# Keeping the attention output of eight chunks in a scratch tensor and adding it at the end

## The chip, the cores and the metric

The kernel runs on one core of a Trainium2 chip. The metric is the device time of one execution in microseconds (us), median over runs. TensorE (PE) does matmuls, VectorE (DVE), ScalarE (ACT) and GpSimd (POOL) elementwise work; SP issues most of the DMAs, GpSimd the indirect and the accumulating ones.

## The reference

One layer on x of shape (4, 2048, 256), f32: a layer norm, then a gated linear attention and a mixture of experts side by side, and their sum with the residual.

```python
xn = _layernorm(x)
# attention: q, k (8 heads of 128), v (8 heads of 64), alpha = sigmoid((xn@Wg+bg)/16)
state = at[..., None, None] * state + kt[..., None] * vt[:, :, None, :]
out_t = jnp.einsum('bhk,bhkv->bhv', qt, state)
attn = (outs * sigmoid(xn @ Wog)) @ Wo
# experts: 64, 8 per token, from 4 of 8 groups, at most 256 tokens each
y = einsum(silu(einsum(buf, w_gate)) * einsum(buf, w_up), w_down)
out = zeros.at[token].add(y_slots * w_slot)
x = x + attn + out
```

## The kernel before

The sequence is cut into C = 16 chunks of 128 positions; one chunk holds those positions of all four batches, so an activation tile of it is 128 partitions by 4 x 256 f32, 512 KB. A step handles one chunk of the attention on all engines, in an order written out by hand, and some other work beside it. Steps 0 to 4 are "norm" steps (layer norm and router), step 5 counts, step 6 makes the expert lists, steps 7 to 14 (E0 = 7 to E1 - 1) are "experts" steps with eight experts each, and step 15 is "last", attention alone. The output projection of chunk c-1 is done in step c: out_proj on TensorE into a PSUM bank, `projected` on VectorE from it into `res`, four pieces (one per batch) that each count `wo_cp` up by one, so that `wo_cp` = 4c says that chunk c-1 is complete in `res`.

Where the result of chunk c-1 goes depends on the step. For chunks 0 to 5 (DIRECT = 6) `projected` adds the residual from `addend` and SP stores `res` to the DRAM tensor `acc` (store_res). The rows of `acc` for chunks 6 to 15 are filled with x by SP in step 1 instead (`init_acc`). The experts' outputs are scattered with addition into `acc` by indirect DMAs of GpSimd, two per expert (`scatter`), after two gathers of the token rows two experts on (`gather`). In the eight experts steps `projected` only copies the bank to `res`, and GpSimd adds `res` to `acc` with an accumulating DMA (add_attention), between two scatters; it waits for the scatters before it, and the next scatter waits for it (`att_added`). Accumulating DMAs of the same rows must not overlap.

After the last expert SP waits for all scatters and gathers, loads rows of chunk 14 to `addend` and of chunk 15 to `addend_end`, and copies chunks 0 to 13 from `acc` to the output, DRAM to DRAM, in one DMA per batch (copy_out). Between them it issues load_carry(C-1, 2) and load_carry(C-1, 3), which wait on TensorE's outputs of the last step (`oi_ps`). Chunks 14 and 15 are finished on VectorE and stored from SBUF. In a step of the loop SP's order is load_decay(c, 3), load_carry(c, 1), next_expert(c, 0), load_carry(c, 2), load_xs(c+1), load_decay(c+1, 0), next_expert(c, 1), and so on; next_expert(c, j) waits for y_ps of expert j and loads the three weight tiles of expert j+2. A DMA queue issues in order: an issue that waits holds all that is behind it.

`arena` is one SBUF tile of 5120 words per partition that successive phases use for their own views; the views of phase 3 (xg, wgu, wde, sg, yb) are the experts'.

Of the kernel before, what the change touches and what calls it, by code (L numbers as in the profile page):

```python
# [5 lines left out]
F32 = mybir.dt.float32  # L6
# [7 lines left out]
ALU = mybir.AluOpType  # L14
# [4 lines left out]
P = 128  # L19
B, S, D = 4, 2048, 256  # L20
# [27 lines left out]
E0 = S_SLOTS + 1  # L48
E1 = E0 + E // STEP_E
DIRECT = E0 - 1  # L50
N_CONSTS = 10
EB = 4

# [16 lines left out]
def build(nc, x_in, Wq, Wk, Wv, Wo, Wg, bg, Wog, gate_w, gate_bias, w_gate, w_up, w_down, out):  # L70
    with ExitStack() as ctx:
# [3 lines left out]
        def sem(name):  # L75
            return ctx.enter_context(nc.semaphore(name))
# [3 lines left out]
        table = nc.dram_tensor("table", (ROWS, XW), F32).ap()  # L80
        decay_dram = nc.dram_tensor("decay_dram", (C, 2, H * B, P), F32).ap()
        acc = nc.dram_tensor("acc", (ROWS, D), F32).ap()

        bank = [ctx.enter_context(nc.psum_tensor(f"bank{i}", [P, 512], F32)) for i in range(8)]

# [44 lines left out]
        def view(phase, shape, dt=F32):  # L130

            words = 1
            for n in shape[1:]:
                words *= n
            lo = used.get(phase, 0)
            used[phase] = lo + words
            assert used[phase] <= ARENA, phase
            a = arena[0:shape[0], lo:lo + words]
            if dt is not F32:
                a = a.bitcast(dt)  # L140
            if len(shape) == 3:
                a = a.rearrange("p (a b) -> p a b", a=shape[1])
            if len(shape) == 4:
                a = a.rearrange("p (a b c) -> p a b c", a=shape[1], b=shape[2])
            return a
# [74 lines left out]
        yb = view(3, [P, 2, NHALF, D])  # L220


        addend_end = xs[:, :, :].rearrange("p k n -> p (k n)").rearrange("p (b d) -> p b d", b=B)
        res_end = qT[:, :, :].rearrange("p u n -> p (u n)").rearrange("p (b d) -> p b d", b=B)

# [54 lines left out]
            sem("xg_ps"), sem("xg_cp"), sem("gu_ps"), sem("sg_ready"), sem("hs_ready"), sem("h_ready"), sem("y_ps"),  # L280
            sem("y_cp"))

        add_in, res_out, copied, end_out = sem("add_in"), sem("res_out"), sem("copied"), sem("end_out")
        att_added = sem("att_added")

        def wait_apart(eng, semaphore, value):

            if not isinstance(value, int):
                value = eng.snap(eng.to_reg(value))
            eng.wait_ge(consts, N_CONSTS)  # L290
            eng.wait_ge(semaphore, value)
# [20 lines left out]
        def _(sp):  # L312
# [29 lines left out]
            def load_carry(c, p):  # L342

                sp.wait_ge(oi_ps, 4 * c + p - 1)
                src = decay_dram[c][1, 2 * B * p:2 * B * (p + 1), :].rearrange("(a r) t -> a (r t)", a=1)
                sp.dma_start(carry[:, p % 2].rearrange("p u b t -> p (u b t)"),
                             src.broadcast_to([P, 2 * BP])).then_inc(carry_in[p % 2], 16)
# [7 lines left out]
            def load_addend(c, src):  # L355

                if not isinstance(c, int) or c > 1:
                    wait_apart(sp, wo_cp, 4 * (c - 1))
                if not isinstance(c, int) or 1 < c <= E0:
                    wait_apart(sp, res_out, 16 * (c - 1))  # L360
                sp.dma_start(addend[:, :, :], src).then_inc(add_in, 16)

# [4 lines left out]
            def next_expert(c, j):  # L367
                e = (c - E0) * STEP_E + j
                sp.wait_ge(y_ps, e + 1)
                load_expert(e + 2, j % 2)  # L370

            def step(c, kind, more=True):
                first = isinstance(c, int) and c == 0
                ends = 8 if not isinstance(c, int) else 6
                load_decay(c, 3)
                if not first:
                    load_carry(c, 1)
                if kind == "norm":
                    norm_io(STEP_N * c + 1, more=True)
                if kind in ("norm", "lists") and not first:  # L380
                    store_res(c, acc_tiles[c - 1])
                if kind == "experts":
                    next_expert(c, 0)
                if not first:
                    load_carry(c, 2)
                load_xs(c + 1)
                load_decay(c + 1, 0)
                if kind == "norm":
                    norm_io(STEP_N * c + 2, more=True)
                if kind == "experts":  # L390
                    next_expert(c, 1)
                    next_expert(c, 2)
                if not first:
                    load_carry(c, 3)
                load_decay(c + 1, 1)
                if kind == "norm" or kind == "lists" and c < S_SLOTS:
                    load_addend(c + 1, x_tiles[c])
                if kind == "experts":
                    next_expert(c, 3)
                    next_expert(c, 4)  # L400
                if first:
                    sp.wait_ge(w_split, 5)
                load_carry(c + 1, 0)
                load_decay(c + 1, 2)
                if kind == "norm":
                    norm_io(STEP_N * c + 3, more)
                if kind == "experts":
                    for j in range(5, ends):
                        next_expert(c, j)
# [30 lines left out]
            sp.wait_ge(x_split, C)  # L440
            sp.dma_start(addend_end, acc_tiles[C - 1]).then_inc(add_in, 16)

            def copy_out(b):
                sp.dma_start(out[b][0:(C - 2) * P, :], acc_batch[b][0:(C - 2) * P, :]).then_inc(copied, 16)

            copy_out(0)
            load_carry(C - 1, 2)
            copy_out(1)
            copy_out(2)
            load_carry(C - 1, 3)  # L450
            copy_out(3)
            store_res(C - 1, out_tiles[C - 2])
            for b in range(B):
                sp.wait_ge(wo_cp, 4 * (C - 1) + b + 1)
                sp.dma_start(out_tiles[C - 1][:, b, :], res_end[:, b, :]).then_inc(end_out, 16)
            sp.wait_ge(copied, 16 * B)
            sp.wait_ge(res_out, 16 * (DIRECT + 1))
            sp.wait_ge(end_out, 16 * B)


        @block.gpsimd
        def _(pool):
# [65 lines left out]
            def scatter(e):  # L528

                for j in range(NHALF):  # L530
                    pool.indirect_dma_start(  # L531
                        out=acc[:, :], out_offset=bass.IndirectOffsetOnAxis(ap=idx_all[:, e, j:j + 1], axis=0),
                        in_=yb[:, e % 2, j, :], in_offset=None, bounds_check=ROWS - 1, oob_is_err=True,
                        compute_op=ALU.add).then_inc(scattered, 16)
# [4 lines left out]
            pool.wait_ge(slot_row_ready, 1)  # L539
            pool.wait_ge(first_cp, 1)  # L540

            def add_attention(c, e):

                pool.wait_ge(wo_cp, 4 * c)
                if e > 0:
                    pool.wait_ge(scattered, 16 * NHALF * e)
                else:
                    pool.wait_ge(init_acc, 16 * B)
                pool.dma_start(acc_tiles[c - 1], res[:, :, :], accum_op=ALU.add).then_inc(att_added, 16)

            def reach_group(g, u):

                wait_past(pool, tok_ps, 2 * (g - 1))
# [12 lines left out]
            pool.wait_ge(init_acc, 16 * B)  # L566
            pool.nop().then_inc(yb_free, 2)
            for e in range(E):
                if e % STEP_E == 0:
                    add_attention(E0 + e // STEP_E, e)  # L570
                pool.wait_ge(y_cp, e + 1)
                gather(e + 2)
                if e > 0:
                    pool.wait_ge(scattered, 16 * NHALF * e)
                    pool.nop().then_inc(yb_free, 1)
                if e % STEP_E == 0:
                    pool.wait_ge(att_added, 16 * (e // STEP_E + 1))
                scatter(e)


        @block.tensor
# [482 lines left out]
        def _(dve):  # L1064
# [255 lines left out]
            def projected(c, b, kind):  # L1320
                dve.wait_ge(wo_ps, 4 * (c - 1) + (b + 1 if kind != "last" else B))
                source = out_bank(c, b)
                if kind == "experts":
                    if b == 0 and isinstance(c, int):
                        dve.wait_ge(res_out, 16 * DIRECT)
                    elif b == 0:
                        dve.wait_ge(att_added, 16 * (c - E0))
                    dve.tensor_copy(res[:, b, :], source).then_inc(wo_cp, 1)
                    return
                if kind == "end":  # L1330
                    if b == 0:
                        dve.wait_ge(add_in, 16 * (DIRECT + 2))
                    tt(res_end[:, b, :], source, addend_end[:, b, :], ALU.add).then_inc(wo_cp, 1)
                    return

                dve.wait_ge(add_in, 16 * (c if kind != "last" else DIRECT + 2))
                tt(res[:, b, :], source, addend[:, b, :], ALU.add).then_inc(wo_cp, 1)

            def expert_hidden(c, j):
# [133 lines left out]
            step(S_COUNT - 1, "norm")  # L1473
            step(S_COUNT, "count")
            step(S_SLOTS, "slots")
            step(E0, "experts")
            with dve.Fori(E0 + 1, E1) as c:
                step(c, "experts")
            step(C - 1, "last")
            for b in range(B):  # L1480
# [27 lines left out]
```

## Time and profile before

| what | value |
|---|---|
| median of 3 runs | 1383.89 us (1382.72 to 1387.77) |
| the profiled execution's own time | 1382.72 us |
| its span | 1381.1 us |
| PE busy | 1303.5 us, 94% |
| DVE busy | 954.0 us, 69% |
| ACT busy | 550.2 us, 40% |
| POOL busy | 516.3 us, 37% |
| DMA | 194.58 MB, mean 141 GB/s |
| chain that ended last | PE 74%, DVE 12%, issue 6%, DMA 4%, ACT 3% |

The span runs from the first to the last instruction of the profiled execution; its own time has the launch and the end around it. Busy time is a share over the whole span, while each stage has its own limit. The chain is followed back from the last instruction, at each step to what released it. Times of an instruction are counted from the span's start.

### The profile page before, as it was taken

The page shows a single profiled execution, that of the slowest core. Times are in us where ns is not written, and L with a number is a line of the kernel's source. Part 1 is how long each engine was busy: PE and PEld are TensorE (multiplying, and loading weights), DVE is VectorE, ACT ScalarE, POOL GpSimd, SP SyncE. Part 2 cuts the span into 40 slices and gives each one's busy share as a digit, 9 for nine tenths or more (in the row PEclk, how much of TensorE's full clock was granted, in tenths as well). Part 3 has the DMA queues.
Part 4 walks back from the last instruction along what each step waited for, and adds up shares of the span by engine and source line. Part 5 has one row for each costly group of instructions (what it writes and reads, how often), then busy time and mean ns, then how long its engine had stood idle before and what let it go on. Part 6 is the DMA issues. An engine that isn't in the chain of part 4 may idle for free.

```text
span 1381.1 us, 27521 instructions
## 1 busy us (share of the span) xinstructions
PE 1303.5 (94%) x9460; PEld 1132.2 (82%) x9460; DVE 954.0 (69%) x2427; ACT 550.2 (40%) x1078; POOL 516.3 (37%) x405
## 2 busy tenths in 40 slices
PE   4899999999999999899999999999999999999998
PEld 3688887888888877688888888888888888888886
DVE  4787878788786658856567576575775766757733
ACT  5555655555653433233333333333333333333322
POOL 1010010010010047546546466365564663645710
PEclk9899999999999999999999999999999999999999
DMA  6367434454342212056656566565564675656663
GB/s 219 128 205 237 143 119 155 127 177 127 126 161 81 78 46 77 32 142 160 153 134 162 112 171 153 131 145 132 142 167 107 172 168 117 157 115 156 160 209 131
DMA packets 124914, 194.58 MB, mean 141 GB/s; under 512 B 12016, under 2 KB 98608, under 8 KB 124592
## 3 DMA queue, kind: packets, MB, share of 16 engines
q1 hardware_dynamic: 94384, 147.99, 33.7%
q0 software_dynamic: 30464, 45.83, 17.9%
q8 instruction: 27, 0.44, 0.1%
q14 instruction: 39, 0.32, 0.1%
HBM read 148.62 MB, written 57.74 MB: 149 GB/s over the span
## 4 chain that ended last, share of the span: by engine, by line
PE 74%; DVE 12%; issue 6%; DMA 4%; ACT 3%; SPq 1%; DVEq 0%; ACTq 0%; POOLq 0%
PE bank L660 19%; PE bank L781 6%; PE bank L737 6%; PE bank L757 6%; PE bank L672 6%; PE bank L704 5%; PE bank L722 5%; PE bank L686 4%; PE bank L725 4%; PE bank L790 4%; DMA arena<-in_L_ffn_w_down_dram 3%; PE bank L695 3%; PE bank L607 2%; PE bank L771 2%; DVE arena L1232 2%
## 5 line engine op out<-in xcount | busy, mean ns | idle before, releaser
L531 POOL DMA_INDIRECT acc<-arena,idx_all x128 | 227.5, 1777 | 83.5 <-DMA acc<-arena,idx_all 45.3
L523 POOL DMA_INDIRECT arena<-table,idx_all x132 | 166.2, 1259 | 179.1 <-DVE arena L1360 139.7
L660 PE MATMUL bank<-xp,wq 128*128 128x512 f32 x768 | 209.6, 408 | 0.0
L660 PE MATMUL bank<-xp,wk 128*128 128x512 f32 x768 | 202.9, 399 | 0.0
L660 PEld LDWEIGHTS bank<-xp,wk 128*128 128x128 f32 x768 | 139.0, 188 | 31.0
L660 PEld LDWEIGHTS bank<-xp,wq 128*128 128x128 f32 x768 | 137.1, 190 | 25.2
L1255 DVE TENSOR_TENSOR_SCAN Dt<-decay,eye_b 128x512 f32<-128x512 f32 x128 | 155.1, 1214 | 1.7 <-DMA decay<-decay_dram 1.7
L704 PE MATMUL bank<-qT,kT 128*128 128x128 f32 x1024 | 136.0, 276 | 2.7 <-ACT kT L955 2.7
L737 PEld LDWEIGHTS bank<-V,kw 128*128 128x128 f32 x960 | 120.2, 192 | 14.9 <-issue 10.4
L704 PEld LDWEIGHTS bank<-qT,kT 128*128 128x128 f32 x1024 | 124.4, 192 | 5.0 <-ACT kT L955 4.5
L737 PE MATMUL bank<-V,kw 128*128 128x64 f32 x960 | 127.3, 276 | 0.0
L955 ACT ACTIVATE qT<-bank 128x512 f32<-128x512 f32 x128 | 76.6, 598 | 101.3 <-PE bank L660 101.3
L955 ACT ACTIVATE kT<-bank 128x512 f32<-128x512 f32 x128 | 76.4, 597 | 101.8 <-PE bank L660 101.7
L672 PE MATMUL bank<-wv,xp 128*128 128x512 f32 x384 | 106.0, 412 | 11.2 <-ACT V L959 10.2
L781 PEld LDWEIGHTS bank<-xgT,wgu_p 128*128 128x128 f32 x768 | 97.9, 188 | 21.5 <-issue 10.8
L1276 DVE TENSOR_TENSOR At<-bank,Dt 128x512 f32<-128x512 f32 x128 | 87.6, 684 | 37.5 <-PE bank L704 36.8
L500 POOL DMA_DIRECT2D table<-arena x16 | 12.6, 786 | 269.8 <-DVE arena L1177 269.8
L781 PE MATMUL bank<-xgT,wgu_p 128*128 128x256 f32 x768 | 103.0, 283 | 8.2 <-DVE xgT L1353 7.3
L722 PE MATMUL bank<-At,V 128*64 128x128 f32 x1024 | 102.7, 281 | 7.8 <-DVE At L1276 7.8
L757 PEld LDWEIGHTS bank<-wo,gT 128*128 128x128 f32 x768 | 98.8, 188 | 9.1 <-DVE gT L1318 2.4
L757 PE MATMUL bank<-wo,gT 128*128 128x256 f32 x768 | 100.7, 281 | 2.8 <-DVE gT L1318 2.2
L974 ACT ACTIVATE xgT<-bank 128x512 fp32r<-128x512 f32 x64 | 38.3, 598 | 162.1 <-PE bank L771 162.1
(153 smaller groups left out, 2228.0 us busy)
## 6 DMA issues: line engine op xcount, KB each, us to landing
decay<-decay_dram SPq DMA_DIRECT2D x64, 512.0 KB, 5.8
carry<-decay_dram SPq DMA_DIRECT2D x60, 512.0 KB, 4.7
arena<-in_L_attn_x_dram SPq DMA_DIRECT2D x16, 512.0 KB, 4.7
table<-arena SPq DMA_DIRECT2D x16, 512.0 KB, 2.9
xT_dram<-arena SPq DMA_DIRECT2D x16, 512.0 KB, 3.0
arena<-in_L_ffn_w_gate_dram SPq DMA_DIRECT2D x64, 128.0 KB, 2.6
arena<-in_L_ffn_w_up_dram SPq DMA_DIRECT2D x64, 128.0 KB, 3.0
arena<-in_L_ffn_w_down_dram SPq DMA_DIRECT2D x64, 128.0 KB, 3.2
```

What stands on the lines that cost most here:

```text
L523: pool.indirect_dma_start(out=xg[:, e % 2, j, :], out_offset=None, in_=table[:, :], in_offset=bass.IndirectOffsetOnAxis(ap=idx_all[:, e, j ...
L531: pool.indirect_dma_start(out=acc[:, :], out_offset=bass.IndirectOffsetOnAxis(ap=idx_all[:, e, j:j + 1], axis=0), in_=yb[:, e % 2, j, :], ...
L660: last = mm(bank[which][:, :], w[:, part, k, h * DK:(h + 1) * DK], xp[:, other, k, :], start=(k + i == 0), stop=(k == KD - 1 and i == 2))
L672: last = mm(bank[4][:, :], xp[:, part, k, b * P:(b + 1) * P], wv[:, other, k, :], start=(k + i == 0), stop=(k == KD - 1 and i == 2))
L704: last = mm(bank[2][:, b * P:(b + 1) * P], kT[:, h % 2, b * P:(b + 1) * P], qT[:, h % 2, b * P:(b + 1) * P], start=True, stop=True)
L722: last = mm(bank[5][u * DV:(u + 1) * DV, b * P:(b + 1) * P], V[:, b, h * DV:(h + 1) * DV], At[:, u, b, :], start=True, stop=is_first(c))
L737: last = mm(bank[6][:, lo:lo + DV], kw[:, b, :], V[:, b, h * DV:(h + 1) * DV], start=True, stop=True)
L757: last = mm(to, gT[:, part, j, b * P:(b + 1) * P], wo[:, other, j, :], start=(j + i == 0), stop=(j == KO - 1 and i == 2))
L781: last = mm(bank[7][:, m * CAP:(m + 1) * CAP], wgu_p[:, part, m, k * I:(k + 1) * I], xgT[:, other, k * CAP:(k + 1) * CAP], start=(k + i == 0),
L955: f(dst[:, h % 2, :], bank[which][:, :], ACT.Copy, scale=scale).then_inc(qk_cp, 1)
L1255: dve.tensor_tensor_scan(Dt[:, h, :, :].rearrange("p b t -> p (b t)"), decay[:, (h // 2) % 2, (h % 2) * BP:(h % 2 + 1) * BP], eye_b[:, :, ...
L1276: tt(At[:, h % 2, :, :], bank[2][:, :].rearrange("p (b t) -> p b t", b=B), Dt[:, h, :, :], ALU.mult)\
```

## The change

The attention results of chunks 6 to 13 are no longer added to `acc` during the experts steps. In each of these steps SP stores `res` to its own place in a new DRAM tensor `aside` (8 x 128 x 1024 f32). At the end, each of the eight chunks is loaded from `acc` and from `aside` into one of two slots of the arena, added on GpSimd, and stored to the output. Chunks 0 to 5 are still copied from `acc` to the output directly, one DMA per chunk. The last chunk's four stores become one. The first experts step of VectorE moves into the loop, since its wait no longer differs. (C = 16 and E1 = 15, so ASIDE = 8.)

```diff
--- before.py
+++ after.py
@@ -48,6 +48,7 @@
 E0 = S_SLOTS + 1
 E1 = E0 + E // STEP_E
 DIRECT = E0 - 1
+ASIDE = E1 - 1 - DIRECT
 N_CONSTS = 10
 EB = 4
 
@@ -80,6 +81,7 @@
         table = nc.dram_tensor("table", (ROWS, XW), F32).ap()
         decay_dram = nc.dram_tensor("decay_dram", (C, 2, H * B, P), F32).ap()
         acc = nc.dram_tensor("acc", (ROWS, D), F32).ap()
+        aside = nc.dram_tensor("aside", (ASIDE, P, B * D), F32).ap()
 
         bank = [ctx.enter_context(nc.psum_tensor(f"bank{i}", [P, 512], F32)) for i in range(8)]
 
@@ -220,6 +222,10 @@
         yb = view(3, [P, 2, NHALF, D])
 
 
+        acc_old = view(4, [P, 2, B, D])
+        att_old = view(4, [P, 2, B, D])
+
+
         addend_end = xs[:, :, :].rearrange("p k n -> p (k n)").rearrange("p (b d) -> p b d", b=B)
         res_end = qT[:, :, :].rearrange("p u n -> p (u n)").rearrange("p (b d) -> p b d", b=B)
 
@@ -280,8 +286,8 @@
             sem("xg_ps"), sem("xg_cp"), sem("gu_ps"), sem("sg_ready"), sem("hs_ready"), sem("h_ready"), sem("y_ps"),
             sem("y_cp"))
 
-        add_in, res_out, copied, end_out = sem("add_in"), sem("res_out"), sem("copied"), sem("end_out")
-        att_added = sem("att_added")
+        add_in, res_out, direct_out = sem("add_in"), sem("res_out"), sem("direct_out")
+        old_in, old_ready, old_out = [sem("old_in0"), sem("old_in1")], sem("old_ready"), sem("old_out")
 
         def wait_apart(eng, semaphore, value):
 
@@ -356,7 +362,6 @@
 
                 if not isinstance(c, int) or c > 1:
                     wait_apart(sp, wo_cp, 4 * (c - 1))
-                if not isinstance(c, int) or 1 < c <= E0:
                     wait_apart(sp, res_out, 16 * (c - 1))
                 sp.dma_start(addend[:, :, :], src).then_inc(add_in, 16)
 
@@ -380,6 +385,9 @@
                 if kind in ("norm", "lists") and not first:
                     store_res(c, acc_tiles[c - 1])
                 if kind == "experts":
+                    wait_apart(sp, wo_cp, 4 * c)
+                    sp.dma_start(aside[c - 1 - DIRECT].rearrange("p (b d) -> p b d", b=B), res[:, :, :])\
+                      .then_inc(res_out, 16)
                     next_expert(c, 0)
                 if not first:
                     load_carry(c, 2)
@@ -440,22 +448,29 @@
             sp.wait_ge(x_split, C)
             sp.dma_start(addend_end, acc_tiles[C - 1]).then_inc(add_in, 16)
 
-            def copy_out(b):
-                sp.dma_start(out[b][0:(C - 2) * P, :], acc_batch[b][0:(C - 2) * P, :]).then_inc(copied, 16)
-
-            copy_out(0)
+            def load_old(i):
+                sp.dma_start(acc_old[:, i % 2], acc_tiles[DIRECT + i]).then_inc(old_in[i % 2], 16)
+                sp.dma_start(att_old[:, i % 2].rearrange("p b d -> p (b d)"), aside[i]).then_inc(old_in[i % 2], 16)
+
+            load_old(0)
+            load_old(1)
             load_carry(C - 1, 2)
-            copy_out(1)
-            copy_out(2)
-            load_carry(C - 1, 3)
-            copy_out(3)
+            for i in range(ASIDE):
+                if i < DIRECT:
+                    sp.dma_start(out_tiles[i], acc_tiles[i]).then_inc(direct_out, 16)
+                sp.wait_ge(old_ready, i + 1)
+                sp.dma_start(out_tiles[DIRECT + i], acc_old[:, i % 2]).then_inc(old_out, 16)
+                if i == 1:
+                    load_carry(C - 1, 3)
+                if i + 2 < ASIDE:
+                    sp.wait_ge(old_out, 16 * (i + 1))
+                    load_old(i + 2)
             store_res(C - 1, out_tiles[C - 2])
-            for b in range(B):
-                sp.wait_ge(wo_cp, 4 * (C - 1) + b + 1)
-                sp.dma_start(out_tiles[C - 1][:, b, :], res_end[:, b, :]).then_inc(end_out, 16)
-            sp.wait_ge(copied, 16 * B)
-            sp.wait_ge(res_out, 16 * (DIRECT + 1))
-            sp.wait_ge(end_out, 16 * B)
+            sp.wait_ge(wo_cp, 4 * C)
+            sp.dma_start(out_tiles[C - 1], res_end).then_inc(res_out, 16)
+            sp.wait_ge(direct_out, 16 * DIRECT)
+            sp.wait_ge(old_out, 16 * ASIDE)
+            sp.wait_ge(res_out, 16 * C)
 
 
         @block.gpsimd
@@ -539,15 +554,6 @@
             pool.wait_ge(slot_row_ready, 1)
             pool.wait_ge(first_cp, 1)
 
-            def add_attention(c, e):
-
-                pool.wait_ge(wo_cp, 4 * c)
-                if e > 0:
-                    pool.wait_ge(scattered, 16 * NHALF * e)
-                else:
-                    pool.wait_ge(init_acc, 16 * B)
-                pool.dma_start(acc_tiles[c - 1], res[:, :, :], accum_op=ALU.add).then_inc(att_added, 16)
-
             def reach_group(g, u):
 
                 wait_past(pool, tok_ps, 2 * (g - 1))
@@ -566,16 +572,18 @@
             pool.wait_ge(init_acc, 16 * B)
             pool.nop().then_inc(yb_free, 2)
             for e in range(E):
-                if e % STEP_E == 0:
-                    add_attention(E0 + e // STEP_E, e)
                 pool.wait_ge(y_cp, e + 1)
                 gather(e + 2)
                 if e > 0:
                     pool.wait_ge(scattered, 16 * NHALF * e)
                     pool.nop().then_inc(yb_free, 1)
-                if e % STEP_E == 0:
-                    pool.wait_ge(att_added, 16 * (e // STEP_E + 1))
                 scatter(e)
+
+
+            for i in range(ASIDE):
+                pool.wait_ge(old_in[i % 2], 32 * (i // 2 + 1))
+                pool.tensor_tensor(acc_old[:, i % 2], acc_old[:, i % 2], att_old[:, i % 2], ALU.add)\
+                    .then_inc(old_ready, 1)
 
 
         @block.tensor
@@ -1321,19 +1329,17 @@
                 dve.wait_ge(wo_ps, 4 * (c - 1) + (b + 1 if kind != "last" else B))
                 source = out_bank(c, b)
                 if kind == "experts":
-                    if b == 0 and isinstance(c, int):
-                        dve.wait_ge(res_out, 16 * DIRECT)
-                    elif b == 0:
-                        dve.wait_ge(att_added, 16 * (c - E0))
+                    if b == 0:
+                        dve.wait_ge(res_out, 16 * (c - 1))
                     dve.tensor_copy(res[:, b, :], source).then_inc(wo_cp, 1)
                     return
                 if kind == "end":
                     if b == 0:
-                        dve.wait_ge(add_in, 16 * (DIRECT + 2))
+                        dve.wait_ge(add_in, 16 * (C - ASIDE))
                     tt(res_end[:, b, :], source, addend_end[:, b, :], ALU.add).then_inc(wo_cp, 1)
                     return
 
-                dve.wait_ge(add_in, 16 * (c if kind != "last" else DIRECT + 2))
+                dve.wait_ge(add_in, 16 * (c if kind != "last" else C - ASIDE))
                 tt(res[:, b, :], source, addend[:, b, :], ALU.add).then_inc(wo_cp, 1)
 
             def expert_hidden(c, j):
@@ -1473,8 +1479,7 @@
             step(S_COUNT - 1, "norm")
             step(S_COUNT, "count")
             step(S_SLOTS, "slots")
-            step(E0, "experts")
-            with dve.Fori(E0 + 1, E1) as c:
+            with dve.Fori(E0, E1) as c:
                 step(c, "experts")
             step(C - 1, "last")
             for b in range(B):
```

## Rows read from the trace of the kernel before

**Rows 1.** The page's first line.
```profile
span 1381.1 us, 27521 instructions
```

**Rows 2.** Windows over the eight experts steps: stretch, length, busy us (instructions), clock, DMA share, GB/s.
```profile
603.00:694.00 91.00, 88.45 (x640) 77.98 (x640) 60.17 (x103) 29.85 (x54) 49.94 (x34) 1.00 0.61 145
694.00:785.00 91.00, 88.56 (x640) 78.13 (x640) 60.04 (x102) 29.78 (x53) 49.22 (x34) 1.00 0.62 144
...
sum 728.00, PE 708.52 PEld 625.12 DVE 481.53 ACT 238.67 POOL 399.69; mean PE 88.56 PEld 78.14 DVE 60.19 ACT 29.83 POOL 49.96
```

**Rows 3.** Waits from 580 to 1320 us: waiter, releaser, total us, times, longest.
```profile
DVE res L1328 <- PE bank L757: 97.2, 32, 5.2
...
POOL acc L549 <- DVE res L1328: 66.6, 7, 10.1
...
ACT wgu_p L980 <- DMA arena<-in_L_ffn_w_down_dram: 24.4, 20, 2.3
```

**Rows 4.** Timelines of DVE, POOL and SP in one experts step; landing of the DMA.
```profile
874.21 0.42 DVE L1328 COPY res<-bank 128x256 f32<-128x256 f32 x1 [2.82 <-PE bank L757]
...
875.82 1.39 POOL L549 DMA_DIRECT2D acc<-res  x1 [10.43 <-issue]
882.75 1.12 POOL L523 DMA_INDIRECT arena<-table,idx_all  x1 [5.54 <-DVE arena L1360]
...
881.04 0.38 SPq L351 DMA_DIRECT2D arena<-in_L_ffn_w_gate_dram  x1
...
acc<-res POOLq DMA_DIRECT2D x1, 512.0 KB, 6.0
```

**Rows 5.** Timeline of SP in the tail: start, us, what.
```profile
1322.60 0.38 SPq L361 DMA_DIRECT2D addend<-acc  x1
1323.02 0.51 SPq L441 DMA_DIRECT2D xs<-acc  x1
...
1337.70 0.35 SPq L346 DMA_DIRECT2D carry<-decay_dram  x1
...
1349.51 0.35 SPq L346 DMA_DIRECT2D carry<-decay_dram  x1
```

**Rows 6.** Timeline of VectorE, its last instruction.
```profile
1378.48 0.42 DVE L1333 TENSOR_TENSOR qT<-bank,xs 128x256 f32<-128x256 f32 x1 [1.00 <-PE bank L757]
```

**Rows 7.** DMA issues from 1315 us on: KB each, median us to landing.
```profile
carry<-decay_dram SPq DMA_DIRECT2D x2, 512.0 KB, 5.1
addend<-acc SPq DMA_DIRECT2D x1, 512.0 KB, 3.9
xs<-acc SPq DMA_DIRECT2D x1, 512.0 KB, 4.9
out_dram<-res SPq DMA_DIRECT2D x1, 512.0 KB, 3.0
out_dram<-qT SPq DMA_DIRECT2D x4, 128.0 KB, 1.7
```

**Rows 8.** SP's timeline around three DMAs of a norm step, and two landings.
```profile
279.67 0.36 SPq L323 DMA_DIRECT2D xT_dram<-arena  x1
280.39 0.41 SPq L326 DMA_DIRECT2D arena<-in_L_attn_x_dram  x1
280.99 0.55 SPq L365 DMA_DIRECT2D acc<-res  x1
...
arena<-in_L_attn_x_dram SPq DMA_DIRECT2D x1, 512.0 KB, 5.3
acc<-res SPq DMA_DIRECT2D x1, 512.0 KB, 6.0
```

**Rows 9.** Windows of the tail in which the DMA engines are full.
```profile
1323.40:1331.50 8.10, 7.73 (x46) 6.42 (x44) 2.54 (x4) 2.12 (x4) 0.00 (x0) 1.00 0.98 356
1338.50:1353.40 14.90, 14.21 (x94) 11.51 (x93) 8.54 (x13) 4.79 (x9) 0.00 (x0) 1.00 0.99 329
```

**Rows 10.** GpSimd's groups by form: shapes, count, busy us, mean ns.
```profile
L501 POOL CAST sel_all<-arena 128x256 f32 x9 | 12.1, 1349 | 0.0
...
L478 POOL TENSOR_SCALAR_AFFINE_SELECT eye_b<-eye_b 128x512 f32<-128x512 f32 x1 | 0.6, 628 | 0.0
```

## The prediction

> **What bounds the kernel now.** I read first the page's span line, then the last step, because the change moves work there. The span is 1381.1 us [rows 1]; the profiled execution's own time is 1382.72 us, so 1.6 us lie around the span. It stands 1.2 us below the 1383.89 us median of the three runs shown. My sum is made against 1382.72.
>
> The windows of the expert steps come second. Eight stretches of 91 us hold all the steps in which attention results are added into `acc`. TensorE is busy 708.5 of 728 us there at full granted clock, and the step written out by hand looks like the first one of the loop (88.45 against 88.56 us busy) [rows 2]. So all that a change can give back in the eight expert steps together is 728 - 708.5 = 19.5 us.
>
> The waits of that part come third [rows 3]. VectorE waits for the output projection (97.2 us) ahead of `res`, never for the accumulating DMA; GpSimd waits for VectorE (66.6 us) ahead of that DMA. It is idle time of engines that are not the bound. The one DMA that holds anybody up is the expert weights' (ScalarE, 24.4 us in 20 waits, 2.3 us at most), and it stays.
>
> The timeline of one step shows why the addition is free today [rows 4]: `res` is complete at 874.21 + 0.42 = 874.63, GpSimd issues the accumulating DMA at 875.82 in 1.39 us, it lands 6.0 us after its issue, and GpSimd's next work, the gather at 882.75, had waited for VectorE. SP's next issue, the weights of expert j=0, is at 881.04.
>
> Last, the tail. From 1322.60, when the last scatter has landed, SP loads the two addends, then sends four large copies, while TensorE is busy with the last chunk; the end is a chain of TensorE and VectorE, with the last add ending at 1378.48 + 0.42 = 1378.90 [rows 5, 6]. A 128 KB store from there lands 1.7 us later, at 1380.6, and the span ends 0.5 us behind it [rows 7].
>
> **The change, part by part: the expert steps.** Eight accumulating DMAs leave GpSimd: 8 x 1.39 us of issue, all inside waits [rows 3, 4]. In their place SP issues one plain 512 KB store per step. Its position is behind load_decay(c, 3) and load_carry(c, 1) and ahead of next_expert(c, 0). It waits for `wo_cp` 4c, which comes at 874.6, while what is queued behind it on SP was issued at 881.04 because y_ps came only then [rows 4]. The store costs about 0.4 us of SP in a gap of 6 us, and it should land 3.0 (alone) to 6.0 us (in company) after issue [rows 7, 8], before or with the weights' start. VectorE's wait on res_out one step later, 91 us on, is over long before. GpSimd's gather(e+2) and scatter(e) do not start earlier, since both hang on y_cp. The written-out step that becomes a loop turn shows no difference today [rows 2]. I put all of this at 0. If that cover were gone, the price would be at most one transfer of 1.5 us per step.
>
> **The tail.** Here the change puts work in. The residual and the experts' sum lie in `acc`, the attention in `aside`, and eight chunks must be loaded (two 512 KB loads each), added on GpSimd and stored, through two slots and one in-order SP queue. Before, those bytes went from DRAM to DRAM without a wait. Six chunks are still copied so, now at 512 KB each. I follow SP.
>
> 1. Addends at 1322.60 and 1323.02 as now, then the four loads of the first two chunks. The present pair shows what two loads cost: the second lands at 1323.02 + 4.9 = 1327.9, so 5.3 us from the first issue; each further one adds 1327.9 - 1326.5 = 1.4 us. The four land by 1333.5. Then SP stands at load_carry(C-1, 2), which can't go before 1337.70 [rows 5, 7]. Even two slow adds are nearly done by then.
> 2. Round 0: behind the carry load (5.1 us from 1337.70, so 1342.8) come the direct copy and the first store. What a 512 KB transfer takes when the engines are full: two windows with a DMA share of 0.98 and 0.99 show 356 GB/s for loads and a copy, and 329 GB/s for copies [rows 9]. 0.524 MB is 1.5 us at the one rate and 1.6 at the other. Store 0 lands at 1342.8 + 1.6 + 1.5 = 1345.9. Lower bound: three DMAs of this size in a row (store, load, store) took 280.99 + 6.0 - 279.67 = 7.3 us [rows 8], which gives 1345.0.
> 3. Rounds 1 to 5. SP waits until store i-1 has landed before it loads chunk i+1, so the queue runs dry at every round. A round is then: two loads 5.3, the direct copy 1.6, the store 1.5, in all 8.4 us. From below: 4 x 1.5 of data and the 1.5 us that a lone store of 3.0 has beside its data, 7.5; at 356 GB/s unrounded 7.4. From above: the three in a row of 7.3 plus 1.5, 8.8. I take 8.4, since its loads are the same rows of `acc` into the same kind of tile. Five rounds: 42.0 us (37 to 44). The fifth ends at 1387.9.
> 4. The carry load for pair 3 goes at i = 1, while SP waits anyway; it was issued at 1349.51 [rows 5], and round 1 ends near 1354, so TensorE's last outputs aren't late.
> 5. GpSimd's add, 128x1024 in f32 with two inputs, isn't in this trace. From below, the f32 select of 128x512 took 628 ns, 1.2 ns per column, so 1.3 us for 1024 columns read once. From above, the strided cast of 128x256 took 1349 ns, 5.3 ns per column: 5.4 us [rows 10]. It is nearest to the select, with a second operand to be read, so I take twice that, 2.5 us. In rounds 1 to 5 it is hidden: chunk i+1's loads land 5.3 us after the round's start and its store is wanted 8.4 us + about 1.5 us after that start, which leaves 4.6 us.
>
> The Trainium skill, GPSIMD Engine Reference, section 3.1, prices the same add at 2048 columns at 4497 ns and so at half of it here, as an estimate of 2.25 us; the sum would be 0.3 us lower.
>
> 6. The last chunk: its loads go when store 5 has landed (1387.9), +5.3, add +2.5, and then three stores in a row (chunk 13, `res`, `res_end`): 3.0 + 1.5 + 1.5 = 6.0 [rows 7, 9]. It lands at 1401.7, the span ends 0.5 later at 1402.2.
>
> **The sum.** 1402.2 - 1381.1 = +21.1 us, so 1382.72 + 21.1 = 1403.8 us, near 1404. Low end of this case: 1345.0 + 37.0 + 5.3 + 1.3 + 6.0 + 0.5 = 1395.1, time 1396.7. High end: 1345.9 + 44.0 + 5.3 + 5.4 + 6.0 + 0.5 = 1407.1, time 1408.7. The four stores of 128 KB that become one of 512 KB (1.7 against 3.0 us) are inside the last term.
>
> **Rule against row.** The fixed part of a DMA, as these rows give it, is 1.5 us for a store (3.0 less 1.5) and 2.4 us for a load (3.9 less 1.5) [rows 7, 9]. The Trainium skill, DMA: Bandwidth & Descriptors, section "Anatomy of one DMA", fits about 2.0 us plus bytes at 436 GB/s. By it a round would be 2.0 + 4 x 1.2 = 6.8 us and the end some 8 us earlier than my sum; the windows at full DMA share show 329 and 356 GB/s, so I stay with the rows.
>
> **Rivals.**
> (a) Brisk rounds, still the end. In the run of three, the load landed at 280.39 + 5.3 = 285.7 and the store behind it at 287.0, 1.3 us on [rows 8]. If a 512 KB transfer costs 1.3 and the turn of a round only the store's 1.5, a round is 4 x 1.3 + 1.5 = 6.7. Then 1345.0 + 33.5 + 5.3 + 2.5 + 3.0 + 2.6 + 0.5 = 1392.4, time 1394.0. For it speaks that pair; against it the 329 and 356 GB/s over 8 and 15 us. The Trainium skill's fit above, DMA: Bandwidth & Descriptors, comes out at nearly the same round.
> (b) The two slots overlap as they are meant to. Then what limits is the cycle of one slot, 5.3 + 2.5 + 3.0 = 10.8 us, 5.4 per chunk: 1345.0 + 7 x 5.4 = 1382.8 for chunk 13, two stores 3.0, 0.5: span 1386.3, time 1387.9, +0.4%, no difference that is told. Against it: 2 MB per round at 356 GB/s are 5.9 us by themselves. It decides if a round is under about 5.7 us.
> (c) Faster. The read half of eight accumulating DMAs goes, and weight loads land sooner. The ceiling is 19.5 us [rows 2], less than the tail's 21.1; only with (b) could it win, and it would then need 12.1 us of the 19.5 from DMAs that collide with no weight load in rows 4. Beyond 12.1 us it decides.
> (d) Slower still. SP's store runs into the weights of expert j=0 in each step: 8 x 1.5 = 12 us more, 1416. In rows 4 there are 6 us between them.
>
> **How the numbers follow.** Long rounds as summed 0.70; (a) 0.12; (b) 0.12; (c) 0.03; (d) 0.03. 0.5% is 6.9 us, about what a measurement of this kernel can tell. Slower: 0.70 + 0.12 + 0.03, with a little taken off for what I don't see, 0.84; same 0.12; faster 0.04. The forecast is 1404; the case's own range, 1397 to 1409, holds 0.70, and reaching down into (a), which begins at 1392 to 1394, makes it 8 in 10: 1392 to 1410.
>
> **What would show it.** Right: expert steps still 91 us apart, GpSimd's rows of accumulating DMA from `res` gone, SP's waits in the tail on DMAs of `out` and `acc`, rounds of about 8 us, the DMA share near full in each, TensorE done near 1379 and idle afterwards, and a chain that ends in DMAs and GpSimd's adds. Wrong: the end still behind TensorE's last projection (then rounds are short), expert steps that are not 91 us, or an add beyond 5.4 us, which would set the rounds itself. The single number on which most hangs is the round's 8.4 us: each 1 us of it is 5 us of the end.

## The result and the profile after

The changed kernel is slower: 1407.70 us median (1406.92 to 1409.47, 4 runs) against 1383.31 us (1381.89 to 1387.77, 4 runs), a ratio of 1.0172, interval 1.0150 to 1.0194, or about 24 us. Its profiled execution has a span of 1408.0 us, 26.9 us more than [rows 1].

That execution is 2 us above the median, so the profiles show a difference somewhat larger than the medians do. First the page of the changed kernel: the span, and the shares of the chain that ended last.

```profile
span 1408.0 us, 27621 instructions
...
PE 70%; DVE 11%; DMA 7%; issue 6%; ACT 3%; SPq 2%; DVEq 0%; POOLq 0%; POOL 0%; ACTq 0%
```

DMA has gone from 4% of the chain to 7%, and SP's issuing (SPq), at 1% before, to 2%. The windows over the eight experts steps, same stretches as [rows 2], say that nothing has happened there:

```profile
sum 728.00, PE 709.09 PEld 624.95 DVE 481.69 ACT 238.43 POOL 388.89; mean PE 88.64 PEld 78.12 DVE 60.21 ACT 29.80 POOL 48.61
```

TensorE is busy 709.1 us there against 708.5. GpSimd lost its 8 x 1.39 us of issue (399.7 to 388.9). SP's timeline in one of these steps, which answers to [rows 4], and the landing of the new store:

```profile
875.38 0.36 SPq L389 DMA_DIRECT2D aside<-res  x1
881.56 0.38 SPq L357 DMA_DIRECT2D arena<-in_L_ffn_w_gate_dram  x1
...
aside<-res SPq DMA_DIRECT2D x1, 512.0 KB, 2.6
```

The store is issued 6.2 us ahead of the weights and lands at 878.0, before they start. Then the tail, SP's timeline from the last scatter's landing on, against [rows 5]:

```profile
1322.73 0.38 SPq L366 DMA_DIRECT2D addend<-acc  x1
...
1337.42 0.34 SPq L352 DMA_DIRECT2D carry<-decay_dram  x1
1337.80 0.68 SPq L460 DMA_DIRECT2D out_dram<-acc  x1
1338.53 0.62 SPq L462 DMA_DIRECT2D out_dram<-arena  x1
1344.82 0.38 SPq L452 DMA_DIRECT2D arena<-acc  x1
...
1349.24 0.34 SPq L352 DMA_DIRECT2D carry<-decay_dram  x1
1354.82 0.37 SPq L452 DMA_DIRECT2D arena<-acc  x1
...
1363.89 0.37 SPq L452 DMA_DIRECT2D arena<-acc  x1
1364.30 0.51 SPq L453 DMA_DIRECT2D arena<-aside  x1
1364.85 0.58 SPq L460 DMA_DIRECT2D out_dram<-acc  x1
1365.48 0.63 SPq L462 DMA_DIRECT2D out_dram<-arena  x1
1372.91 0.37 SPq L452 DMA_DIRECT2D arena<-acc  x1
...
1383.76 0.37 SPq L452 DMA_DIRECT2D arena<-acc  x1
...
1393.15 0.37 SPq L452 DMA_DIRECT2D arena<-acc  x1
...
1401.97 0.51 SPq L370 DMA_DIRECT2D out_dram<-res  x1
1402.52 1.04 SPq L470 DMA_DIRECT2D out_dram<-qT  x1
```

Each row of L452 is SP released by the landing of a store, so their distances are the rounds: 10.0, 9.07, 9.02, 10.85 and 9.39 us, 9.67 on average. (The first of them also holds the second carry load.) The chain that ended last says the same; two of its stores, and SP's load between them:

```profile
1365.48 7.41 DMA out_dram<-arena
...
1372.91 0.37 SPq L452
...
1375.69 8.06 DMA out_dram<-arena
```

VectorE's last instruction, the one of [rows 6], starts at 1378.24, as early as before:

```profile
1378.24 0.42 DVE L1339 TENSOR_TENSOR qT<-bank,xs 128x256 f32<-128x256 f32 x1 [1.00 <-PE bank L765]
```

So TensorE and VectorE are done at 1378.7, and the span ends 29 us later, behind SP's rounds. What fills a round is seen by cutting the third (1363.89 to 1372.91) into windows of 1 us (the last three columns are the granted clock, the DMA share and GB/s):

```profile
1363.89:1364.89 1.00, 1.00 (x5) 0.49 (x3) 0.96 (x4) 0.25 (x1) 0.00 (x0) 1.00 0.00 0
1364.89:1365.89 1.00, 0.32 (x3) 0.30 (x3) 1.00 (x2) 0.60 (x1) 0.00 (x0) 1.00 0.22 51
1365.89:1366.89 1.00, 1.00 (x10) 0.95 (x9) 0.37 (x3) 0.00 (x0) 0.00 (x0) 1.00 0.95 334
...
1369.89:1370.89 1.00, 0.17 (x4) 0.00 (x0) 0.69 (x1) 0.06 (x1) 1.00 (x1) 1.00 1.10 386
1370.89:1371.89 1.00, 0.00 (x0) 0.00 (x0) 0.40 (x1) 0.57 (x1) 0.75 (x1) 1.00 0.61 214
1371.89:1372.91 1.02, 0.67 (x5) 0.67 (x6) 0.30 (x1) 0.00 (x0) 0.00 (x0) 1.00 0.04 15
```

Nearly 2 us of idle DMA engines after the issue, 5 to 6 us of full ones, and 1 to 1.4 us that are nearly idle before the store counts as landed and SP issues again.

### The profile page after: what moved, and what is told of

It reads as the page before. It is cut to its first block, busy times and chain, and to the rows that moved or that the text cites. A ratio compares the mean times of both kernels' runs of the same rounds, so it can differ in the third digit from the quotient of the medians.

```text
span 1408.0 us, 27621 instructions
## 1 busy us (share of the span) xinstructions
PE 1304.0 (93%) x9460; PEld 1131.9 (80%) x9460; DVE 957.4 (68%) x2427; ACT 550.2 (39%) x1078; POOL 524.0 (37%) x405
## 4 chain that ended last, share of the span: by engine, by line
PE 70%; DVE 11%; DMA 7%; issue 6%; ACT 3%; SPq 2%; DVEq 0%; POOLq 0%; POOL 0%; ACTq 0%
PE bank L668 18%; PE bank L745 6%; PE bank L789 6%; PE bank L765 6%; PE bank L680 5%; PE bank L712 4%; PE bank L730 4%; PE bank L694 4%; PE bank L733 3%; PE bank L798 3%; DMA arena<-in_L_ffn_w_down_dram 3%; PE bank L703 3%; DMA out_dram<-arena 3%; PE bank L615 2%; PE bank L779 2%
## 5 line engine op out<-in xcount | busy, mean ns | idle before, releaser
L668 PEld LDWEIGHTS bank<-xp,wq 128*128 128x128 f32 x768 | 137.0, 190 | 25.2
L745 PEld LDWEIGHTS bank<-V,kw 128*128 128x128 f32 x960 | 120.0, 191 | 14.9 <-issue 10.4
L680 PE MATMUL bank<-wv,xp 128*128 128x512 f32 x384 | 106.0, 412 | 11.5 <-ACT V L967 10.5
```

The costliest lines, as they stand in the source:

```text
L668: last = mm(bank[which][:, :], w[:, part, k, h * DK:(h + 1) * DK], xp[:, other, k, :], start=(k + i == 0), stop=(k == KD - 1 and i == 2))
L680: last = mm(bank[4][:, :], xp[:, part, k, b * P:(b + 1) * P], wv[:, other, k, :], start=(k + i == 0), stop=(k == KD - 1 and i == 2))
L745: last = mm(bank[6][:, lo:lo + DV], kw[:, b, :], V[:, b, h * DV:(h + 1) * DV], start=True, stop=True)
```

## The experiments

Executions of one kernel spread by several us on these chips (the kernel before from 1381 to 1391), and much of that lies ahead of the tail. So besides the ratios I compare the length of the tail in each profile, from SP's load of the addend (which waits for the last scatter) to the span's end: 1381.1 - 1322.60 = 58.5 us before, 1408.0 - 1322.73 = 85.3 us after. The first experiment has the tail of the kernel before, and there it took 1385.8 - 1326.20 = 59.6 us, so a difference of about 1 us between two tails says nothing.

**One part alone: the experts steps.** The plain store stays, the rounds go.

```diff
...
-            load_old(0)
-            load_old(1)
...
+            copy_out(0)
             load_carry(C - 1, 2)
+            copy_out(1)
+            copy_out(2)
...
```

> The experts steps of the changed kernel with the tail of the kernel before: res goes to aside by a plain SP store in each experts step, aside is never read, and chunks 0 to 13 are copied from acc DRAM to DRAM. It leaves out the attention part of chunks 6 to 13. My theory (the experts steps give nothing, the whole loss is in the tail): 1381 to 1385 us, the same as the kernel before. Rival (the plain store hinders the expert weights, or the loop turn costs): 1 to 1.5 us per step, 1391 to 1396. Rival (the accumulating DMAs cost something and their going is hidden by the tail's loss): below 1379.

Measured: 1387.16 us median (12 runs) against 1385.95 (22 runs), ratio 1.0004, interval 0.9991 to 1.0018. The windows of the eight experts steps:

```profile
sum 728.00, PE 707.97 PEld 623.91 DVE 482.51 ACT 238.40 POOL 389.80; mean PE 88.50 PEld 77.99 DVE 60.31 ACT 29.80 POOL 48.73
```

The removal of the accumulating DMAs, the store and the loop turn are worth nothing either way, within 0.2%. So the loss of 1.7% is in the tail. The absolute figure is 2 us over my bounds, but the kernel before, too, was 2.6 us slower on that chip than beside the result.

**The direct copies out of the rounds.**

```diff
             load_old(1)
+            for i in range(DIRECT):
+                sp.dma_start(out_tiles[i], acc_tiles[i]).then_inc(direct_out, 16)
             load_carry(C - 1, 2)
             for i in range(ASIDE):
-                if i < DIRECT:
-                    sp.dma_start(out_tiles[i], acc_tiles[i]).then_inc(direct_out, 16)
```

> The changed kernel with the six direct copies issued before the rounds instead of one in each. My theory (a round is the data queued in it plus one turn of the emptied queue): each of the five rounds loses the direct copy's 1.6 to 2 us and goes from 9.7 to near 7.9 us, round 0 ends 2 to 3 us later behind the copies: 1400 to 1403 us. Rival (a round is set by waits alone, store, load and add): no change in the rounds, 1409 to 1411.

Measured: 1404.80 us (4 runs), ratio 1.0130, interval 1.0106 to 1.0154. SP's timeline has the rounds, first and last of the five:

```profile
1328.39 0.38 SPq L366 DMA_DIRECT2D addend<-acc  x1
...
1353.57 0.38 SPq L452 DMA_DIRECT2D arena<-acc  x1
...
1360.84 0.37 SPq L452 DMA_DIRECT2D arena<-acc  x1
...
1383.08 0.37 SPq L452 DMA_DIRECT2D arena<-acc  x1
...
1390.58 0.37 SPq L452 DMA_DIRECT2D arena<-acc  x1
```

A round is (1390.58 - 1353.57) / 5 = 7.40 us, 2.27 less than with the copy in it, a little more than I gave the copy. Round 0 ends 25.2 us after the addend's issue against 22.1 (behind six copies). The tail is 1405.6 - 1328.39 = 77.2 us, 8.1 shorter. Between the ratios, 1.0172 and 1.0130, lie 5.8 us, less than between the tails; the median is 1.8 us over the 1400 to 1403 that I gave. The rounds did change, so the waits-alone rival falls.

**The add made tiny.**

```diff
-                pool.tensor_tensor(acc_old[:, i % 2], acc_old[:, i % 2], att_old[:, i % 2], ALU.add)\
+                pool.tensor_tensor(acc_old[:, i % 2, :, 0:2], acc_old[:, i % 2, :, 0:2], att_old[:, i % 2, :, 0:2],
+                                   ALU.add)\
```

> The changed kernel with the GpSimd add cut to two columns of each of the four batches (the other columns keep acc alone). My theory: only the last add is on the path, 2.3 us: 1405 us. Rival (the adds, and their sharing of SBUF with VectorE, set the rounds): 5 to 8 times 2.3 us, 1389 to 1396. In both, VectorE's subtraction into gT that took 2.78 us beside an add falls back to 0.7 us.

Measured: 1408.36 us (4 runs), ratio 1.0166, interval 1.0143 to 1.0188; the tail is 1404.3 - 1322.72 = 81.6 us, 3.7 shorter, and the rounds are (1391.36 - 1345.09) / 5 = 9.25 us. I had given 1405, 2.3 us for the one add that is not hidden. The median is 3.4 us above that and shows no difference; of the tail's 3.7 us the last add explains 2.1 (2.34 against 0.21 us), and the rest I can't tell from the spread of single rounds. The rival, adds that set the rounds, stood for 11.5 us or more and falls. The adds of the changed kernel, and VectorE's subtraction beside the third of them:

```profile
1331.06 2.37 POOL L585 TENSOR_TENSOR arena<-arena 128x1024 f32<-128x1024 f32 x1 [10.63 <-DMA arena<-aside]
1333.79 2.98 POOL L585 TENSOR_TENSOR arena<-arena 128x1024 f32<-128x1024 f32 x1 [0.36 <-DMA arena<-aside]
1350.46 2.40 POOL L585 TENSOR_TENSOR arena<-arena 128x1024 f32<-128x1024 f32 x1 [13.69 <-DMA arena<-aside]
...
1399.18 2.34 POOL L585 TENSOR_TENSOR arena<-arena 128x1024 f32<-128x1024 f32 x1 [7.12 <-DMA arena<-aside]
...
1350.63 2.78 DVE L1326 TENSOR_TENSOR gT<-gated,gT 128x512 fp32r<-128x512 f32 x1 [0.70 <-ACT gT L977]
```

The same two lines of VectorE and GpSimd with the tiny add:

```profile
1350.65 0.51 POOL L585 TENSOR_TENSOR arena<-arena 128x8 f32<-128x8 f32 x1 [16.25 <-DMA arena<-aside]
...
1350.40 0.69 DVE L1327 TENSOR_TENSOR gT<-gated,gT 128x512 fp32r<-128x512 f32 x1 [0.70 <-ACT gT L978]
```

**One load less per round.**

```diff
             def load_old(i):
                 sp.dma_start(acc_old[:, i % 2], acc_tiles[DIRECT + i]).then_inc(old_in[i % 2], 16)
-                sp.dma_start(att_old[:, i % 2].rearrange("p b d -> p (b d)"), aside[i]).then_inc(old_in[i % 2], 16)
...
-                pool.wait_ge(old_in[i % 2], 32 * (i // 2 + 1))
-                pool.tensor_tensor(acc_old[:, i % 2], acc_old[:, i % 2], att_old[:, i % 2], ALU.add)\
+                pool.wait_ge(old_in[i % 2], 16 * (i // 2 + 1))
+                pool.tensor_tensor(acc_old[:, i % 2], acc_old[:, i % 2], acc_old[:, i % 2], ALU.add)\
```

> The changed kernel without the loads of aside (acc is added to itself, so the attention part of chunks 6 to 13 is left out and acc doubled). My theory: each round is shorter by one 512 KB load, 1.4 us of data and 0.55 us of SP issue, 9.7 to 7.7 or 8.2 us; with the last chunk's load, 9 to 12 us less in all: 1396 to 1400 us. Rival (two loads in parallel cost no more than one): 1405 to 1409.

Measured: 1399.06 us (4 runs), ratio 1.0089, interval 1.0066 to 1.0112. In SP's timeline the rounds begin and end at

```profile
1347.87 0.37 SPq L452 DMA_DIRECT2D arena<-acc  x1
...
1385.97 0.37 SPq L452 DMA_DIRECT2D arena<-acc  x1
```

so (1385.97 - 1347.87) / 5 = 7.62 us, 2.05 less; the tail is 1398.9 - 1324.99 = 73.9 us, 11.4 shorter. The rival, two loads that cost no more than one, falls. On average a 512 KB transfer in such a round costs 2.05 us (load) or 2.27 us (copy). At the rate of full engines it is 1.4 to 1.6. The 0.55 to 0.6 us that SP takes to issue it would fill the gap, since the store that SP waits for is issued last, but that is not shown, and the windows speak against it, as the engines are full in the middle of a round. Taken round by round, the differences run from 1.4 to 3.5 us: the third round, 9.02 us in the changed kernel, is 7.50 and 7.54 in these two, which is the data alone, and the largest differences come from the fourth, of 10.85 us. What makes up the rest stays open.

**A third slot.** SP now waits for the store before the last one, so the queue holds work while a landing is reported.

```diff
...
             load_old(1)
+            load_old(2)
...
-                if i + 2 < ASIDE:
-                    sp.wait_ge(old_out, 16 * (i + 1))
+                if 0 < i < ASIDE - 2:
+                    sp.wait_ge(old_out[(i - 1) % 2], 16 * ((i - 1) // 2 + 1))
                     load_old(i + 2)
...
```

> The changed kernel with a third slot, in a tile that is free at the end, and SP waiting for the store before the last one instead of the last. The queue no longer runs dry. My theory (about 3.5 us of each 9.7 us round is the turn of an empty queue, the rest data at 330 to 360 GB/s): the rounds go to 6.0 to 6.5 us, 1388 to 1392 us. Rival (the sum of bytes sets it, the queue is full anyway): 9.7 us rounds remain, 1405 to 1409.

Measured: 1391.75 us (9 runs), ratio 1.0045, interval 1.0030 to 1.0059; tail 1390.9 - 1324.95 = 66.0 us, 19.3 shorter. With three slots SP's stores go out at 1361.88, 1367.99, 1373.46 and 1379.15, in rounds of 6.1, 5.5 and 5.7 us. Windows of just those, and for comparison two rounds of the changed kernel:

```profile
1361.88:1367.99 6.11, 5.58 (x52) 4.53 (x48) 3.66 (x5) 2.16 (x4) 2.44 (x1) 1.00 1.07 390
1367.99:1373.46 5.47, 4.45 (x46) 3.67 (x46) 2.85 (x5) 0.79 (x3) 2.36 (x1) 1.00 1.07 392
1373.46:1379.15 5.69, 4.37 (x26) 4.37 (x27) 1.21 (x3) 0.54 (x1) 2.38 (x1) 0.75 1.07 386
```

```profile
1354.82:1363.89 9.07, 8.73 (x69) 7.37 (x70) 4.02 (x7) 2.46 (x5) 2.38 (x1) 1.00 0.71 235
1363.89:1372.91 9.02, 6.15 (x56) 4.83 (x55) 4.38 (x8) 2.08 (x4) 2.35 (x1) 1.00 0.67 233
```

The same four transfers per round, the engines full instead of two thirds full: 9.67 us become 5.8. The rival that the bytes set the rounds falls, as waits alone and the add did above: what made the rounds long is the queue that runs dry. Not all of the 19.3 us is the rounds' own, though. The third slot also lets the two loads of one more chunk go ahead of the carry load, into a stretch in which the engines had little to do (a DMA share of 0.28 from 1331.50 to 1337.40 in the changed kernel); at 390 GB/s they are 2.7 us, an estimate.

**Both mends.** Three slots, and the direct copies ahead of the rounds.

> Both mends of the tail together: three slots, and the six direct copies ahead of the rounds, where the DMA engines were idle between 1333 and 1337 us. My theory (with the queue kept full only bytes count, and bytes moved into an idle stretch are saved): about 4 us less than three slots alone, 1386 to 1389 us, still a little over the kernel before, whose end TensorE sets. Rival (with three slots the rounds are now set by store, load and add in turn): the same as three slots alone, 1390 to 1393.

Measured: 1391.09 us (9 runs), ratio 1.0040, interval 1.0026 to 1.0054, against 1.0045 (1.0030 to 1.0059) for three slots alone: no gain that can be told. That is over the 1386 to 1389 that I gave, and within the rival's 1390 to 1393. The profile has a tail of 1388.3 - 1325.33 = 63.0 us, 3 us shorter, but the medians don't bear it out. With three slots and the copies gone the window of the last round shows the engines less than full:

```profile
1371.91:1377.72 5.81, 3.63 (x33) 3.39 (x30) 1.71 (x3) 0.63 (x1) 2.38 (x1) 0.84 0.95 330
```

And the rounds no longer set the end. VectorE's last add, and the last store, which waits for it:

```profile
1382.56 0.42 DVE L1345 TENSOR_TENSOR qT<-bank,xs 128x256 f32<-128x256 f32 x1 [1.00 <-PE bank L771]
...
1383.02 0.77 SPq L475 DMA_DIRECT2D out_dram<-qT  x1
```

The store goes 0.04 us after the add's end, so TensorE's last projection is the limit again, as in the kernel before; with three slots alone it went at 1385.37, 2.7 us after the add (1382.28 + 0.42). Shorter rounds could bring nothing more. What is left over the kernel before is in part the last store, which lands 4.8 us after its issue, behind two others, where the small ones of [rows 7] take 1.7.

**Half of the change.** Four chunks aside instead of eight; the lines are against the changed kernel.

```diff
...
-ASIDE = E1 - 1 - DIRECT
+ASIDE = 4
+EM = E1 - ASIDE
+OLD = EM - 1
...
-                if i < DIRECT:
-                    sp.dma_start(out_tiles[i], acc_tiles[i]).then_inc(direct_out, 16)
+                sp.dma_start(out[i][0:OLD * P, :], acc_batch[i][0:OLD * P, :]).then_inc(direct_out, 16)
...
             for e in range(E):
+                if e % STEP_E == 0 and e // STEP_E < EM - E0:
+                    add_attention(E0 + e // STEP_E, e)
```

> Half of the change: the first four experts steps add res to acc with GpSimd's accumulating DMA as the kernel before, the last four store it to aside; four chunks go through the rounds, the other ten are copied in one DMA per batch, one in each round, and the last chunk keeps its four stores. My theory (the loss is the rounds that stick out behind TensorE's end at 1379; four chunks need one long round beside round 0 and then 15 us, up to about 1375): the same as the kernel before, within 2 us. Rival (each chunk put aside costs its 2.6 us share of the loss wherever it lies): +12 us, 1396.

Measured: 1386.44 us (12 runs) against 1385.59 (28 runs), ratio 1.0002, interval 0.9990 to 1.0014. SP's timeline shows where the last of the four chunks goes:

```profile
1353.87 0.38 SPq L462 DMA_DIRECT2D arena<-acc  x1
...
1365.84 0.37 SPq L462 DMA_DIRECT2D arena<-acc  x1
...
1374.03 0.38 SPq L471 DMA_DIRECT2D out_dram<-arena  x1
```

This round takes 12.0 us, with a bigger copy in it, and still the last of these stores is issued at 1374.0, ahead of the 1386 us at which the last projection ends in that execution. Four chunks cost nothing, eight cost 24 us: the price isn't per chunk, it is what sticks out behind TensorE.

**The last store in one piece**, in the kernel before.

```diff
-            for b in range(B):
-                sp.wait_ge(wo_cp, 4 * (C - 1) + b + 1)
-                sp.dma_start(out_tiles[C - 1][:, b, :], res_end[:, b, :]).then_inc(end_out, 16)
+            sp.wait_ge(wo_cp, 4 * C)
+            sp.dma_start(out_tiles[C - 1], res_end).then_inc(end_out, 16)
...
```

> The kernel before with the last chunk stored in one DMA of 512 KB instead of four of 128 KB. My theory: 3.0 us to landing instead of 1.7, +1.3 us, 0.1%. Rival: nothing, or as much as the 5.0 us landing seen in the changed kernel, +3.3 us, where two other stores were just ahead of it.

Measured: 1388.33 us (12 runs) against 1385.59, ratio 1.0012, interval 0.9998 to 1.0026. The store lands in 2.9 us in the profile, 1.2 more than each of the four small ones of [rows 7]; 1.3 us would be 0.09%, inside the interval, and so would be nothing. 3.3 us is not wholly excluded.

## Why the prediction was right

The direction, the place and the mechanism held; the size was 5.8 us short in the span (1402.2 against 1408.0) and 4 us in the median (1403.8 against 1407.70). One term was outside its bounds, and with it the profiled span lies 0.9 us above the upper end of 1407.1; the median lies 1.0 us inside the upper end of the case's own range.

- **The experts steps at 0.** Shown: the part alone measures 1.0004 (0.9991 to 1.0018). The store landed 3.6 us before the weights were issued. The rivals that a faster or a slower experts step decides, (c) and (d), are out.
- **Round 0.** Forecast to end at 1345.9, ended at 1344.8: -1.1 us.
- **The rounds, the term that was mis-sized.** 8.4 us each with 8.8 as the upper end; 9.67 measured, 48.3 against 42.0 us for five: +6.3 us. I had the store's transfer start as if the round's four transfers were packed from SP's first issue, with only the fixed part of a load added. The windows of 1 us show idle time at both ends, about 2 us before the data and 1 to 1.4 us after it, and each transfer costs 2.05 to 2.27 us by the two runs that take one out, where I had 1.4 to 1.6. The DMA share times the length of each of the five rounds (0.79, 0.71, 0.67, 0.70, 0.70) gives 6.9 us of full engines and 2.8 us without work per round, an estimate, against 6.0 and 2.4 in my sum. A part of the 6.9 is the carry load of step 4, which I put at nothing since SP waits anyway; but its 512 KB pass through the same engines in the first round (260 GB/s over 10.0 us are 2.6 MB, against 2.1 in the next). The sign that I named, a DMA share near full in each round, did not come, and did not follow from the sum either: 6.0 of 8.4 us are 0.71. The three DMAs in a row of [rows 8], on which the upper end rested, gave 7.3 us with hardly a wait before them.
- **The add.** Forecast 2.5 us from a select's row, 2.34 to 2.40 measured in seven of the eight, 2.98 in one. The Trainium skill, GPSIMD Engine Reference, section 3.1, halved to 2.25 us as an estimate, is 4 to 6% under the seven. That the add is hidden in all rounds but the last held in the sense that rounds with a tiny add are still 9.25 us.
- **The last chunk.** 14.3 us forecast from the last store's landing to the span's end, 1408.0 - 1393.15 = 14.9 measured: its loads took 6.0 instead of 5.3, the three stores 6.0 as forecast. The three errors, -1.1 + 6.3 + 0.6, make the 5.8 us.
- **The rule against the row.** The Trainium skill, DMA: Bandwidth & Descriptors, section "Anatomy of one DMA", gave a round of 6.8 us by its fit, which the page gives for one DMA issued by GpSimd, while SP issues these. For rounds whose queue runs dry it is too short by 2.9 us. The three-slot rounds, whose engines are full throughout, show 386 to 392 GB/s, between the 356 that I took from [rows 9] and the page's 436.
- **Rivals (a) and (b),** brisk or overlapping rounds: neither, at 9.67 us a round. (b) put 0.4% on slots that overlap, with rounds under about 5.7 us. Three slots come to 5.8 us, and the kernel ends 0.45% over the kernel before, about where (b) stood.

## What to carry to other kernels

Work put off to the end is free only as far as another engine's work covers it: here four chunks fit under the last step and eight did not, and no gain in the middle paid for them because nothing had waited there. Two slots are not a double buffer when one in-order queue must see a store land before it may load: the queue runs dry every round, and a third slot that lets it wait for the store before the last was worth 19 of the 27 us by which the tail had grown (1.3 of 1.7% by the ratios). Price such a loop by the whole time between two landings, with the idle engines at both of its ends, rather than by bytes.

## What the runs showed of the hardware

VectorE's subtraction of two SBUF tiles of 128x512, 0.69 us by itself, took 2.78 us when GpSimd's add of 128x1024 began 0.17 us before it, ending 0.55 us after the add; with the tiny add it took 0.69 us again. A later one, at 1362.45, met the end of the next add, took 1.17 us, and again ended 0.5 us after it. So in these two cases the subtraction looks held until the add is over. The Trainium skill, GPSIMD Engine Reference, section 8 "Key points", names such contention where VectorE reads two SBUF inputs, and the trace agrees. Here it was off the chain that ended last. The plain store of `res` landed in 2.6 us in the step shown, where the accumulating DMA of the same tile took 6.0 [rows 4]; SP's issue took 0.36 us against GpSimd's 1.39.
